# A bound on the indices of every indirect gather in a relational graph layer

## The chip, the cores and the metric

The kernel runs on one core of a Trainium2 chip. The metric is the device time of one execution in microseconds. The engines are TensorE (PE), VectorE (DVE), ScalarE (ACT), GpSimd (POOL) and SyncE (SP). Each has a sequencer that reads its instructions in order; in profile rows a name that ends in q (POOLq, SPq) is that sequencer's own work, such as register settings, branches, semaphores and DMA issues.

## The reference

There are 12,500 nodes with 64 features, 200,000 edges sorted by target node, and 64 relation types. Each edge takes the feature row of its source node, scales it by the edge's weight and sends it through its relation's 64 x 64 matrix to its target. A residual branch and two normalisations follow.

```
W   = einsum('rb,bio->rio', comp, basis)
msg = node_feats[src] * norm
s   = segment_sum(msg, etype * N + dst, num_segments=R * N).reshape(R, N, -1)
h   = relu(einsum('rni,rio->no', s, W) + bias)
y   = h + relu(node_feats @ res_w.T + res_b)
z   = (y - mean(y)) * rsqrt(var(y) + eps) * gamma + beta     # over the nodes
out = layernorm(x + z, axis=-1)
```

## The kernel before

Edges are handled in tiles of 128. The first 520 tiles are "direct": the kernel gathers the source node's row of x for each edge and multiplies by the relation's matrix afterwards. The other 1,043 tiles are read from a table in device memory that holds x times W for every node and every relation (message_table, 98 tiles of 128 nodes, 64 rows of 64 values per node, so 802,816 rows).

In the first stage PE computes the table, ACT (L646) and DVE (L835) copy it from PSUM into y_stage, and SP stores it (L328, store_tile). Beside that POOL gathers the direct rows (L397, gather_direct): 104 batches of 5 gathers, each of 128 rows, into a ring of six buffers in h_arena. SP stores each batch to x_direct (L333, store_direct), between two tiles of the table, in a fixed order; POOL waits for that store before it fills the same buffer again. After the last batch POOL waits until the whole table is stored (L406), reads two flags (L303, L304) and branches (L445).

In the second stage POOL gathers 128 rows of the table for each remaining tile (L439, gather_table), four tiles to a group, in straight-line code. PE sums the four tiles of a group into a window of nodes (L503), DVE adds the window to the result (L903). The direct tiles are summed between the groups, eight to a turn (PE L527, L541; ACT L690, L692, L701; DVE L910, L918, L925, L930, L941). Before group n POOL waits only for the sum of group n - 4, whose slots it will overwrite. A tail of about 96 us follows with the residual sum, the statistics and the normalisations.

Both kinds of gather are indirect DMAs issued by POOL: the source row of each of the 128 destination partitions is an int32 index that lies in SBUF (direct_src or row_index). An indirect DMA may be given a largest legal index. The kernel before gives none. The last gather of all has 64 rows in place of 128.

Of the kernel before, what the change touches and what calls it, by code (L numbers as in the profile page):

```python
# [34 lines left out]
N_NODES = 12500  # L35
N_EDGES = 200000
F = 64
RELS = 64
# [65 lines left out]
def gnn_program(nc, x_rows, x2T, src_cols, type_cols, dst_cols, dst_flat, weight_cols, basis2, compT,  # L104
# [5 lines left out]
    with ctx:  # L110
# [189 lines left out]
        def modes(engine):  # L300

            engine.wait_ge(flag_ready, 1)
            group_span = engine.value_load(span_max[0:1, 0:1], min_val=0, max_val=N_NODES)  # L303
            direct_span = engine.value_load(span_max[0:1, 1:2], min_val=0, max_val=2 * N_NODES)  # L304
            return group_span, direct_span
# [63 lines left out]
        @block.gpsimd  # L369
        def _(pool):  # L370
            nc.gpsimd.iota(node_iota[:, :], [[1, WIDE]], base=0, channel_multiplier=0,
                           allow_small_or_imprecise_dtypes=True).then_inc(constants, 1)
            nc.gpsimd.iota(key_iota[:, :], [[1, 2], [RELS, NARROW], [2, REL_PAIRS]], base=0, channel_multiplier=0,
                           allow_small_or_imprecise_dtypes=True).then_inc(constants, 1)
            nc.gpsimd.memset(combine[:, :], 0.0).then_inc(constants, 1)
            nc.gpsimd.memset(identity[:, :], 0.0).then_inc(constants, 1)
            nc.gpsimd.memset(ones[:, :], 1.0).then_inc(constants, 1)
            nc.gpsimd.memset(eps_col[:, :], BN_EPS).then_inc(constants, 1)
            pool.wait_ge(constants, 7)

            nc.gpsimd.affine_select(out=identity[:, :], in_=identity[:, :], compare_op=ALU.not_equal, fill=1.0,
                                    base=0, pattern=[[-1, F]], channel_multiplier=1).then_inc(constants, 1)
            nc.gpsimd.affine_select(out=combine[:, :], in_=combine[:, :], compare_op=ALU.not_equal, fill=1.0,
                                    base=-F, pattern=[[-1, F]], channel_multiplier=1).then_inc(constants, 1)

            def gather_direct(b):
                s = b % RING
                if b == 0:
                    pool.wait_ge(s_direct_first, 16)
                elif b * BATCH == FIRST_COLUMNS:  # L390
                    pool.wait_ge(s_direct_src, 16)
                if b >= RING:
                    pool.wait_ge(direct_stored[s], 16 * (b // RING))
                pool.sem_inc(wait_carrier, 1)
                for k in range(BATCH):
                    t = b * BATCH + k
                    pool.indirect_dma_start(  # L397
                        out=direct_rows[:, s, k, :], out_offset=None, in_=x_rows,
                        in_offset=bass.IndirectOffsetOnAxis(ap=direct_src[:, t:t + 1], axis=0),
                    ).then_inc(direct_gathered[s], 16)  # L400

            for b in range(BATCHES):
                gather_direct(b)

            for s in range(2 * UNITS):
                pool.wait_ge(stored[s], 16 * (NODE_TILES // 2))  # L406

            def gather(slot, rows=P):
                pool.indirect_dma_start(
                    out=gathered_rows[0:rows, slot, :], out_offset=None, in_=table,  # L410
                    in_offset=bass.IndirectOffsetOnAxis(ap=index_slot[0:rows, slot:slot + 1], axis=0),
                ).then_inc(gathered[slot], 16)

            def gather_groups(first, turns):
                with pool.Fori(0, turns) as i:
                    for q in range(QUADS):

                        pool.wait_ge(index_ready, QUADS * i + q + 1)
                        pool.sem_inc(wait_carrier, 1)
                        for k in range(GROUP):  # L420
                            gather(q * GROUP + k)
                for n in range(turns * QUADS, GROUPS - first):
                    pool.wait_ge(index_ready, n + 1)
                    for k in range(GROUP):
                        tile = (first + n) * GROUP + k
                        if tile < EDGE_TILES:
                            gather(n % QUADS * GROUP + k, P if tile < EDGE_TILES - 1 else LAST_TILE_ROWS)

            def gather_table():
                for n in range(GROUPS - FIRST_GROUP):  # L430
                    if n >= QUADS:
                        pool.wait_ge(window_summed, n - QUADS + 1)
                    pool.sem_inc(wait_carrier, 1)
                    for k in range(GROUP):
                        tile = (FIRST_GROUP + n) * GROUP + k
                        slot = n % QUADS * GROUP + k
                        rows = P if tile < EDGE_TILES - 1 else LAST_TILE_ROWS
                        if tile < EDGE_TILES:
                            pool.indirect_dma_start(  # L439
                                out=gathered_rows[0:rows, slot, :], out_offset=None, in_=table,  # L440
                                in_offset=bass.IndirectOffsetOnAxis(ap=row_index[0:rows, tile:tile + 1], axis=0),
                            ).then_inc(gathered[slot], 16)

            group_span, direct_span = modes(pool)
            with pool.If((group_span < WINDOW) & (direct_span < NARROW)):  # L445
                gather_table()
            with pool.Else():
                gather_groups(0, ALL_TURNS)

            pool.wait_ge(h_done, 1)  # L450

            pool.wait_ge(res_free, RES_CHUNKS + 1)
            for c, (c0, m) in enumerate(CHUNKS):
                if c % 3 != 0:
                    pool.wait_ge(relu_ready, c + 1)
                    nc.gpsimd.tensor_tensor(xT[0:F, c0:c0 + m], hT[:, c0:c0 + m], xT[0:F, c0:c0 + m],
                                            ALU.add).then_inc(y_ready_pool, 1)

            for b, (_, m, k) in enumerate(BLOCKS):
                if b % 2 == 1:  # L460
                    s = b % ZS
                    pool.wait_ge(inverse_ready, b + 1)
                    z = z_buf[0:m, s, 0:k * F].rearrange("p (k f) -> p k f", k=k)
                    nc.gpsimd.tensor_tensor(z, z, deviation[0:m, s, 1, 0:k].unsqueeze(2).broadcast_to([m, k, F]),
                                            ALU.mult).then_inc(z_ready_odd, 1)
# [719 lines left out]
```

## Time and profile before

| | us |
|---|---|
| median of 3 runs | 2133.97 |
| lowest, highest | 2132.52, 2139.61 |
| the profiled execution | 2139.76 |
| its span, first to last instruction | 2137.9 |
| mean granted TensorE clock in it | 0.864 of full speed |

Everything read from the trace is of the one profiled execution. A row of a group gives line, engine, operation, what it writes and reads and how many there are, then the busy time and the mean duration of one, then the idle time of the engine just before these instructions and what ended it. "Issue" is time in which the engine waited for nothing that the profile shows.

### The profile page before, as it was taken

To read this page: it belongs to the slowest core of one execution; us is meant where nothing else is said; L and a number is where in the kernel's file an instruction comes from. 1 tells how busy PE (TensorE), PEld (TensorE's weight loads), DVE (VectorE), ACT (ScalarE), POOL (GpSimd) and SP (SyncE) were. 2 spreads that over 40 slices of the span, in tenths; PEclk is the share of its full clock that TensorE was granted. 3 is DMA by queue.
4 is the path that set the end of the run, shared out by engine and by line. 5 is a ranking of instruction groups with operands and counts; after the bars stand their busy time and mean duration, and the time that the engine had idled before them with its cause. 6 is when DMAs were issued, how large, how long until landed. Compare 5 with 4: busy or idle time off the path is not lost.

```text
span 2137.9 us, 42610 instructions
## 1 busy us (share of the span) xinstructions
PE 1568.1 (73%) x12063; PEld 1046.1 (49%) x12112; DVE 1253.2 (59%) x3942; ACT 661.2 (31%) x1105; POOL 1568.8 (73%) x1597
## 2 busy tenths in 40 slices
PE   5898899999970767776776667776777777677738
PEld 2333333333320556655565555555555565565528
DVE  6666766665551555565655556555555656665564
ACT  4333333333330323233332323333232333333242
POOL 6577777777777777777777777777777777777751
PEclk8999999999995788779779897889888778978869
DMA  9999999999992111111111111111111111111101
GB/s 336 334 409 396 399 401 400 400 400 398 400 399 78 39 38 38 38 38 38 38 39 38 37 39 37 38 38 39 38 37 38 38 38 38 38 38 37 36 6 60
DMA packets 163354, 308.06 MB, mean 144 GB/s; under 512 B 38532, under 2 KB 85579, under 8 KB 162989
## 3 DMA queue, kind: packets, MB, share of 16 engines
q1 hardware_dynamic: 111825, 255.66, 30.8%
q0 software_dynamic: 50016, 51.30, 12.2%
q10 hardware_dynamic: 1482, 0.79, 0.1%
q14 instruction: 25, 0.20, 0.0%
q8 instruction: 6, 0.10, 0.0%
HBM read 81.84 MB, written 225.77 MB: 144 GB/s over the span
## 4 chain that ended last, share of the span: by engine, by line
POOL 46%; issue 23%; SPq 15%; PE 5%; DMA 5%; DVE 4%; ACT 0%; ACTq 0%; DVEq 0%; POOLq 0%
POOL gathered_rows L439 43%; SPq L328 12%; DMA message_table<-y_stage 4%; SPq L333 3%; POOL h_arena L397 3%; PE psum L605 2%; PE psum L489 1%; PE psum L488 1%; PE psum L490 1%; DVE y_stage L1079 1%; DMA row_index<-src_cols 1%; DVE xT L1065 0%; DMA x_direct<-h_arena 0%; DVE y_stage L835 0%; PE psum L541 0%
## 5 line engine op out<-in xcount | busy, mean ns | idle before, releaser
L439 POOL DMA_INDIRECT gathered_rows<-message_table,row_index x1043 | 1039.3, 996 | 317.9 <-issue 317.5
L503 PE MATMUL psum<-y_stage,gathered_rows 128*64 128x128 f32 x2086 | 454.8, 325 | 442.9 <-DMA gathered_rows<-message_table,row_index 381.8
L397 POOL DMA_INDIRECT h_arena<-x_rows,direct_src x520 | 498.3, 958 | 183.3 <-issue 150.2
L503 PEld LDWEIGHTS psum<-y_stage,gathered_rows 128*64 128x64 f32 x2086 | 254.2, 156 | 624.0 <-DMA gathered_rows<-message_table,row_index 527.9
L701 ACT COPY y_stage<-psum 128x512 f32<-128x512 f32 x260 | 267.4, 1029 | 319.7 <-PE psum L541 319.7
L835 DVE COPY y_stage<-psum 128x1024 f32<-128x1024 f32 x196 | 239.6, 1225 | 190.8 <-DMA message_table<-y_stage 134.2
L646 ACT COPY y_stage<-psum 128x1024 f32<-128x1024 f32 x196 | 198.2, 1012 | 401.9 <-DMA message_table<-y_stage 330.0
L541 PE MATMUL psum<-y_stage,w_pairs 128*64 128x64 f32 x4160 | 320.5, 247 | 0.2 <-ACT y_stage L701 0.2
L541 PEld LDWEIGHTS psum<-y_stage,w_pairs 128*64 128x64 f32 x4160 | 319.5, 163 | 0.8 <-ACT y_stage L701 0.4
L489 PE MATMUL psum<-w_mid,x_hm 128*128 128x512 bf16 x784 | 300.4, 383 | 25.4 <-DVE x_hl L817 14.4
L488 PE MATMUL psum<-w_lowhigh,x_hl 128*128 128x512 bf16 x735 | 281.9, 384 | 48.7 <-DVE y_stage L835 20.0
L490 PE MATMUL psum<-w_high,x_hm 128*128 128x512 bf16 x784 | 300.1, 383 | 0.0
L527 PE MATMUL psum<-y_stage 128*64 128x256 bf16 x3120 | 297.5, 307 | 1.6 <-DVE y_stage L930 0.7
L903 DVE TENSOR_TENSOR h_arena<-h_arena,psum 64x128 f32 x261 | 72.9, 279 | 382.8 <-PE psum L503 382.8
L888 DVE TENSOR_SCALAR y_stage<-node_iota,dst_key,weight 128x128 f32<-128x128 f32 x1044 | 295.7, 349 | 0.5 <-DVE h_arena L871 0.5
L918 DVE TENSOR_SCALAR y_stage<-key_iota,direct_key 128x512 bf16<-128x512 f32 x520 | 251.3, 506 | 0.0
L527 PEld LDWEIGHTS psum<-y_stage 128*64 128x64 bf16 x3120 | 217.3, 123 | 13.5 <-issue 9.2
L488 PEld LDWEIGHTS psum<-w_lowhigh,x_hl 128*128 128x128 bf16 x784 | 76.4, 97 | 240.5 <-issue 127.3
L690 ACT CAST y_stage<-y_stage 128x128 bf16<-128x128 f32 x260 | 78.4, 301 | 241.7 <-DVE y_stage L910 241.7
L941 DVE TENSOR_TENSOR h_arena<-h_arena,psum 64x8 f32 x520 | 78.0, 150 | 93.0 <-PE psum L541 92.1
L692 ACT CAST y_stage<-y_stage 128x128 bf16<-128x128 f32 x260 | 77.4, 298 | 164.8 <-DVE y_stage L925 164.8
L490 PEld LDWEIGHTS psum<-w_high,x_hm 128*128 128x128 bf16 x784 | 77.1, 98 | 94.8 <-issue 3.7
(88 smaller groups left out, 816.9 us busy)
## 6 DMA issues: line engine op xcount, KB each, us to landing
message_table<-y_stage SPq DMA_DIRECT2D x392, 512.0 KB, 9.1
gathered_rows<-message_table,row_index POOLq DMA_INDIRECT x1043, 2.5
x_direct<-h_arena SPq DMA_DIRECT2D x104, 160.0 KB
y_stage<-x_direct SPq DMA_DIRECT2D x260, 64.0 KB, 1.9
h_arena<-x_rows,direct_src POOLq DMA_INDIRECT x520
xT<-x2T SPq DMA_DIRECT2D x1, 6144.0 KB, 30.8
out<-y_stage SPq DMA_DIRECT2D x12, 256.0 KB, 2.0
h_arena<-basis SPq DMA_DIRECT2D x1, 2048.0 KB, 8.4
```

The costliest lines, as they stand in the source:

```text
L328: sp.dma_start(table_tiles[2 * i + t, :, u * UNIT:(u + 1) * UNIT], stage(t, u)).then_inc(stored[t * UNITS + u], 16)
L397: pool.indirect_dma_start(out=direct_rows[:, s, k, :], out_offset=None, in_=x_rows, in_offset=bass.IndirectOffsetOnAxis(ap=direct_src[:, t ...
L439: pool.indirect_dma_start(out=gathered_rows[0:rows, slot, :], out_offset=None, in_=table, in_offset=bass.IndirectOffsetOnAxis(ap=row_index ...
L488: nc.tensor.matmul(psum[:, at], x_hl[:, t, :], w_lowhigh[:, at], start=True, stop=False)
L489: nc.tensor.matmul(psum[:, at], x_hm[:, t, :], w_mid[:, at], start=False, stop=False)
L490: last = nc.tensor.matmul(psum[:, at], x_hm[:, t, :], w_high[:, at], start=False, stop=True)
L503: last = nc.tensor.matmul(psum[0:F, q * BANK:q * BANK + width], gathered_rows[0:rows, slot, :], rhs(k, rows), start=(k == 0), stop=(k == t ...
L527: last = nc.tensor.matmul(psum[parity * F:(parity + 1) * F, bank + j * half:bank + (j + 1) * half], parts[:, part, q % 2, j * F:(j + 1) * ...
L541: last = nc.tensor.matmul(psum[0:F, 6 * BANK:6 * BANK + DIRECT_PER_TURN * NARROW], w_pairs[:, r, :], pair_sums[:, r, :], start=(r == 0), s ...
L701: nc.scalar.copy(pair_sums[:, :, q * columns:(q + 1) * columns].rearrange("p r (j n) -> p j n r", j=PAIR), psum[:, bank:bank + BANK].rearr ...
L888: last = nc.vector.tensor_scalar(select[:, s, k, :], node_iota[:, 0:WINDOW], dst_key[:, bass.ds(t, 1)], weight[:, bass.ds(t, 1)], ALU.is_e ...
L918: last = nc.vector.tensor_scalar(pair_select[:, q % 2, j, :], key_iota[:, :], direct_key[:, bass.ds(n * PAIR + j, 1)], None, ALU.is_equal)
```

## The change

Both calls that gather on the branch which runs are given a bound: the largest row number of x (12,499) for the direct gathers, and 799,999 for those from the table. The indices of this input never exceed it, so the data that move are the same. The call on the other branch (L409) stays as it was. An index over the bound would count as an error.

```diff
@@ -397,6 +397,7 @@
                     pool.indirect_dma_start(
                         out=direct_rows[:, s, k, :], out_offset=None, in_=x_rows,
                         in_offset=bass.IndirectOffsetOnAxis(ap=direct_src[:, t:t + 1], axis=0),
+                        bounds_check=N_NODES - 1,
                     ).then_inc(direct_gathered[s], 16)
@@ -439,6 +440,7 @@
                             pool.indirect_dma_start(
                                 out=gathered_rows[0:rows, slot, :], out_offset=None, in_=table,
                                 in_offset=bass.IndirectOffsetOnAxis(ap=row_index[0:rows, tile:tile + 1], axis=0),
+                                bounds_check=N_NODES * RELS - 1,
                             ).then_inc(gathered[slot], 16)
```

In the built program the bound is no constant inside the gather. Ahead of each of the 1,563 gathers stands one more instruction of POOL's sequencer, which sets a register to the bound, and the gather names that register as one more operand. Nothing else differs: the other engines' programs, the waits, the order of the gathers and what they read and write are the same.

## Rows read from the trace of the kernel before

**Rows 1.** The page: busy time, share of the span and instructions of each engine.
```profile
PE 1568.1 (73%) x12063; PEld 1046.1 (49%) x12112; DVE 1253.2 (59%) x3942; ACT 661.2 (31%) x1105; POOL 1568.8 (73%) x1597
```

**Rows 2.** The page: the chain that ended last, by engine.
```profile
POOL 46%; issue 23%; SPq 15%; PE 5%; DMA 5%; DVE 4%; ACT 0%; ACTq 0%; DVEq 0%; POOLq 0%
```

**Rows 3.** The page: the two groups of gathers.
```profile
L439 POOL DMA_INDIRECT gathered_rows<-message_table,row_index x1043 | 1039.3, 996 | 317.9 <-issue 317.5
...
L397 POOL DMA_INDIRECT h_arena<-x_rows,direct_src x520 | 498.3, 958 | 183.3 <-issue 150.2
```

**Rows 4.** Line L397 from 109 us on: duration ns min/median/max, first and last start.
```profile
L397 POOL DMA_INDIRECT h_arena<-x_rows,direct_src x460: 940/944/1397, 108.3 to 683.6; - x154
```

**Rows 5.** Timeline of ACT, two copies of one tile of the table and the last.
```profile
608.34 1.01 ACT L646 COPY y_stage<-psum 128x1024 f32<-128x1024 f32 x1 [2.20 <-DMA message_table<-y_stage]
...
614.46 1.01 ACT L646 COPY y_stage<-psum 128x1024 f32<-128x1024 f32 x1 [2.31 <-DMA message_table<-y_stage]
...
635.75 1.01 ACT L646 COPY y_stage<-psum 128x1024 f32<-128x1024 f32 x1 [2.04 <-DMA message_table<-y_stage]
```

**Rows 6.** Windows: us, busy (x) of PE, PEld, DVE, ACT, POOL; clock, DMA share, GB/s.
```profile
200.00:400.00 200.00, 182.87 (x794) 75.05 (x810) 131.23 (x237) 67.17 (x67) 151.22 (x161) 0.99 1.02 400
...
1500.00:2040.00 540.00, 387.69 (x3791) 309.59 (x3791) 320.11 (x1247) 167.14 (x338) 413.53 (x416) 0.83 0.19 37
```

**Rows 7.** Waits of SP's queue for gathered direct rows.
```profile
SPq L333 <- DMA h_arena<-x_rows,direct_src: 42.6, 8, 6.0
```

**Rows 8.** Timeline of POOL: start, duration, idle before; where the stages meet.
```profile
683.60 0.94 POOL L397 DMA_INDIRECT h_arena<-x_rows,direct_src  x1 [0.30 <-issue]
684.85 0.94 POOL L439 DMA_INDIRECT gathered_rows<-message_table,row_index  x1 [0.30 <-issue]
```

**Rows 9.** Groups by line, POOL alone, up to 109 us and from 109 us on.
```profile
L397 POOL DMA_INDIRECT h_arena<-x_rows,direct_src x61 | 63.0, 1033 | 43.3 <-DMA x_direct<-h_arena 18.1 <-issue 17.9 <-DMA direct_src<-src_cols 7.3
...
L397 POOL DMA_INDIRECT h_arena<-x_rows,direct_src x460 | 436.3, 948 | 141.1 <-issue 132.3 <-DMA x_direct<-h_arena 8.9
```

**Rows 10.** Register settings: POOL's at L383, SP's at L328.
```profile
L383 POOLq MOVE  x1: 29/29/29, 2.5 to 2.5; - x1
...
L328 SPq MOVE message_table<-y_stage x384: 29/29/38, 52.3 to 638.3; - x192
```

**Rows 11.** The chain in order of time: start, us, what; SP's setting up of one store.
```profile
302.04 0.05 SPq L328
302.09 0.04 issue
302.16 0.03 issue
302.19 0.99 SPq L328
```

**Rows 12.** Lines L303, L304 and L445 on POOL's sequencer: duration min/median/max, first and last start.
```profile
L303 POOLq TENSOR_LOAD <-span_max x1: 503/503/503, 669.9 to 669.9; - x1
...
L304 POOLq TENSOR_LOAD <-span_max x1: 300/300/300, 670.7 to 670.7; - x1
...
L445 POOLq COMPARE_BRANCH  x2: 38/39/40, 671.5 to 2026.0; - x2
```

**Rows 13.** Line L439: duration ns min/median/max, first and last start.
```profile
L439 POOL DMA_INDIRECT gathered_rows<-message_table,row_index x1043: 903/947/1992, 684.8 to 2040.8; - x174
```

**Rows 14.** Line L394, 9 to 17.5 us: the marker at the head of each batch.
```profile
L394 POOLq EVENT_SEMAPHORE  x4: 17/17/17, 9.4 to 16.9; - x4
```

**Rows 15.** Timeline of POOL: the last two gathers, of 128 and of 64 rows.
```profile
2039.54 0.94 POOL L439 DMA_INDIRECT gathered_rows<-message_table,row_index  x1 [0.30 <-issue]
2040.79 0.90 POOL L439 DMA_INDIRECT gathered_rows<-message_table,row_index  x1 [0.30 <-issue]
```

## The prediction

> **What bounds the kernel now.** The busy shares come first, and they mislead a little: PE and POOL both stand at 73% [rows 1], so neither looks like a wall. The chain of waits decides: POOL holds 46% of it and "issue" another 23% [rows 2]. The two groups of gathers tell what that issue time is. The 1,043 table gathers are busy 1039.3 us and idle 317.9 us before them, nearly all of it issue, and the 520 direct ones 498.3 and 183.3 [rows 3]. So 0.30 us stands ahead of every gather, whatever surrounds it. One gather of 944 ns, the median of the direct ones [rows 4], makes with its 0.30 us a pitch of 1.25 us, and POOL runs at that pitch from 108 us to 2041.7 us with almost no other pause.
>
> Is something else equally late? In the first stage a tile of the table takes 6.12 us (two copies of ACT one tile apart, 608.34 and 614.46 [rows 5]), while a batch of five gathers takes 5 x 1.25 = 6.24 us. The DMA engines are full there (share 1.02) beside POOL's 161 gathers in 200 us [rows 6], but the table is done first: ACT's last copy starts at 635.75 [rows 5], SP then waits eight times, 42.6 us in all, for direct rows [rows 7], and POOL goes on to 684.5 [rows 8]. In the second stage PE is busy 387.7 of 540 us and DVE 320.1 [rows 6]; both have room. Every nanosecond on a gather is therefore paid, and the tail behind the last gather is untouched.
>
> **How many gathers count.** Up to 109 us POOL waited 18.1 us for ring buffers to come free (and 7.3 us for the first indices), so a small addition to the first 60 gathers goes into those waits. From 108 us on the direct gathers, 460 of them, waited only 8.9 us in all for buffers [rows 9], and most of that lies within the 0.30 us that each has anyway. That makes 460 + 1,043 = 1,503 gathers on the path. One nanosecond per gather is 1.5 us of time.
>
> **Part 1, the register setting.** 1,563 settings are added on POOL's sequencer. One costs 29 ns there, and 29 ns 384 times on SP [rows 10]. With the pauses around it, the bound is SP's stretch from the end of its address arithmetic to the issue, 302.09 to 302.19, 0.10 us, which holds one setting; 0.04 of that is a pause that stands there in any case [rows 11]. So 0.03 to 0.06 us, if it were on the path, which is 44 to 90 us. I cost it at nothing, for this reason. POOL's sequencer passes the branch behind the last table gather at 2026.0 [rows 12], and the last of those gathers starts on the engine at 2040.8 [rows 13]: it is 14.8 us ahead, twelve gathers. Before the queue fills, it passes four batch markers between 9.4 and 16.9 us [rows 14], 15 gathers in 7.5 us, 0.50 us each. Against a pitch of 1.25 us it has 0.75 us to spare per gather, and takes 0.03 to 0.06. The strongest row is the meeting of the stages: the sequencer does two loads of 503 and 300 ns and a branch there [rows 12], and the engine's pause between the two gathers is still 0.30 us [rows 8]. The cover is gone only if naming a register makes the sequencer hold the gather until the queue ahead is empty.
>
> **Part 2, the bound in the gather itself.** This is the term that no row shows, since no gather before carries a bound. The work belongs to the engine's own 944 ns, which nothing hides. The rows that come nearest are the last two gathers: 128 rows take 0.94 us and 64 rows 0.90 [rows 15], which is the least of its line, 903 ns [rows 13]; the usual one takes 944 [rows 4]. So 41 ns for 64 rows, 0.64 ns per row, 82 ns for everything that is done per row in a full gather; the other 860 ns are the same whatever the number of rows. A comparison with a bound is a part of the per-row work and cannot be a large one: the index is already read and turned into an address. I take a quarter of those 82 ns, **20 ns**; the bounds are nothing (the comparison runs in the shadow of something slower, or is made already against a default) and half, 41 ns. 1,503 x 20 ns = 30 us; 1,503 x 41 ns = 62 us.
>
> One rule of the notes speaks for more. The Trainium skill (GPSIMD Engine Reference, Performance pitfalls for Q7 kernels) puts a compare-and-select at 2.03 cycles an element on these cores, 1.03 when unrolled by two. At the 1.2 GHz that the skill's first page (Trainium Kernel Development and Optimization, NeuronCore Architecture) gives GpSimd, that is an estimate of 110 to 217 ns for 128 indices. The trace does not agree so far: at 0.64 ns a row, all of the per-row work takes less than one such cycle [rows 13, 15].
>
> **Part 3, what moves with it.** The data, the semaphores and the order are the same. A batch then takes 6.34 us in place of 6.24, so SP waits longer for direct rows between the table's tiles, and the table is done some us later, still more than 30 us ahead of POOL. A table gather takes 996 ns on average against a median of 947 [rows 3, 13], some 50 ns that depend on what the other engines do at that moment. A longer pitch shifts this; I cost it at nothing and keep it for the lower side.
>
> **The sum** is made against the profiled execution, 2139.8 us (span 2137.9 and 1.9 around it): 2139.8 + 30 = 2169.8. That execution lies 5.8 us over the median of the runs, so the predicted median is 2134 + 30 = **2164 us**.
>
> **Rivals.**
>
> A, the forecast: the bound costs each gather 4 to 41 ns. 2140 to 2196 us. For it: the work is on POOL's engine, whose every nanosecond counts. Against it: 860 of 944 ns do not depend on the rows, and there may be slack inside.
>
> B, the bound is free, or the change adds nothing that is not done already: the gather compares with some largest index in any case, and the register only replaces a default. Then each gather stays at 944 ns. It decides below 4.3 ns a gather, since 0.3% of 2134 us, about what a measurement of this kernel can tell from no change, is 6.4 us and 6.4 / 1,503 = 4.3 ns. 2128 to 2140 us, most likely 2134. This is the side on which the kernel is not slower. For it: durations of 944 ns repeat to a few ns, which looks like a fixed sequence with one slow member.
>
> C, the setting or the handing over of the register is on the path after all: the pause of 0.30 us grows by 0.03 to 0.06 us. 2178 to 2224 us. Against it stand the twelve gathers of lead.
>
> D, the bound is tested row by row outside the present per-row work, so that this work doubles or triples: 82 to 164 ns a gather, 1,503 x 82 to 164 ns = 123 to 246 us, 2257 to 2380 us. This is the mechanism of the skill's rule above. The same case takes in the loss of the lead, where the sequencer's 0.50 us comes on top of each gather; that would be 752 us more.
>
> E, faster: with no cost of its own the bound shifts the pitch so that POOL meets less of what stretches 944 to 996 ns in the table gathers. 1,043 x 52 ns = 54 us is all that is there; half of it gives 2107 us. I know of no row that makes a shift go this way rather than the other.
>
> **How the numbers follow.** Chances: A 0.45, B 0.30, C 0.10, D 0.08, E 0.07. The predicted time is A's, 2164 us. The range leaves out D and E (0.15) and takes in the bounds of A, B and C: from 2126 to 2230 us. Slower by over 0.3%: A, C and D, 0.63. Within: B, 0.30. Faster: E, 0.07.
>
> **What would show it.** In the profile after, L398 or its neighbour (direct) and L440 (table) should show a median some 20 ns over 944 and 947, with the idle time before them still 0.30 us each. A median of 944 says B. A pause of 0.33 to 0.36 us says C. A median over 1,020 ns says D. The branch behind the last gather should still be passed 14 to 15 us before that gather starts; if not, the lead is lost. The 64-row gather tells how the cost scales: with half the addition of a full one, it is per row; with the same, it is fixed work per gather, and my reason for its size is wrong even if the total fits. The end of POOL's first stage should move by 460 x 20 ns = 9 us, from 684.5 to 694, and the tail from the start of the last gather to the end should stay at 97 us. The prediction fails as a whole if the time of a gather is not what changes.

## The result and the profile after

| | before | after |
|---|---|---|
| median of 4 runs | 2133.24 us | 2227.95 us |
| lowest, highest | 2132.12, 2139.61 | 2225.41, 2228.70 |
| span of the profiled execution | 2137.9 | 2226.0 |

The table has one execution of the kernel before that the earlier table lacks. The kernel is slower by 94.7 us; the ratio is 1.0435, with a 95% interval from 1.0413 to 1.0458. The direction and the range (2126 to 2230 us) of the prediction hold, its number does not: 30 us were forecast. That the range holds is luck, as is told below. The two profiled executions differ by 88.1 us, since the one of before lay 6.5 us over its median.

The page of the changed kernel, busy time and the chain by engine, beside [rows 1] and [rows 2]:

```profile
PE 1585.6 (71%) x12112; PEld 1054.4 (47%) x12112; DVE 1247.1 (56%) x3942; ACT 661.5 (30%) x1105; POOL 1658.0 (74%) x1597
...
POOL 50%; issue 34%; SPq 5%; PE 4%; DVE 3%; DMA 2%; POOLq 2%; ACT 0%; DVEq 0%
...
L440 POOL DMA_INDIRECT gathered_rows<-message_table,row_index x1043 | 1093.8, 1049 | 317.9 <-issue 317.6
...
L397 POOL DMA_INDIRECT h_arena<-x_rows,direct_src x520 | 533.1, 1025 | 181.2 <-issue 162.7
```

POOL's busy time grew by 89.2 us with the same 1,597 instructions. Against [rows 3] the table gathers went from 996 to 1049 ns on average and the direct ones from 958 to 1025; the idle time before the table gathers is 317.9 us in both, so the pause of 0.30 us did not change. The whole difference lies inside the gathers.

The two gathers of the changed kernel, with the register settings of POOL's sequencer and the branch behind the last gather (min/median/max ns, first and last start; the branch has its first pass between the stages):

```profile
L397 POOLq MOVE  x520: 29/29/29, 9.3 to 700.2; - x174
L397 POOL DMA_INDIRECT h_arena<-x_rows,direct_src x520: 1004/1010/2081, 10.2 to 716.3; - x174
...
L440 POOLq MOVE  x1043: 29/29/29, 703.6 to 2111.7; - x174
L440 POOL DMA_INDIRECT gathered_rows<-message_table,row_index x1043: 961/1011/1938, 717.6 to 2127.9; - x174
...
L447 POOLq COMPARE_BRANCH  x2: 38/39/40, 703.5 to 2112.5; - x2
```

The median of a direct gather is 1010 ns where it was 944 [rows 4], of a table gather 1011 where it was 947 [rows 13]: 64 to 66 ns more. The 1,563 settings are there, 29 ns each. The last of them starts at 2111.7 and the last gather at 2127.9: the sequencer still runs 16 us ahead. It passes the branch at 2112.5, 15.4 us before that gather, where it was 14.8. The minimum of L440 is again the gather of 64 rows, 961 ns against 903.

The timeline of POOL in the changed kernel, where the stages meet and at the last two gathers, beside [rows 8] and [rows 15]:

```profile
716.25 1.01 POOL L397 DMA_INDIRECT h_arena<-x_rows,direct_src  x1 [0.30 <-issue]
717.57 1.01 POOL L440 DMA_INDIRECT gathered_rows<-message_table,row_index  x1 [0.30 <-issue]
...
2126.63 1.01 POOL L440 DMA_INDIRECT gathered_rows<-message_table,row_index  x1 [0.30 <-issue]
2127.94 0.96 POOL L440 DMA_INDIRECT gathered_rows<-message_table,row_index  x1 [0.30 <-issue]
```

So the 88.1 us come in three parts. The first stage ends 32.7 us later (717.57 against 684.85). From the first table gather to the last it takes 1410.4 us where it took 1355.9, 54.4 more. The rest is 1.0 us in the tail.

The first stage shows one thing more, in the waits of SP's queue:

```profile
SPq L333 <- DMA h_arena<-x_rows,direct_src: 188.6, 64, 6.4
```

Before, SP waited 8 times, 42.6 us, for direct rows [rows 7]; now 64 times, 188.6 us. The stores of the table, which had a pace of their own (6.12 us a tile against POOL's 6.24 a batch), are now paced by it too. ACT's last copy of the table starts 20 us later than in [rows 5], still 61 us before the first table gather:

```profile
656.19 1.01 ACT L648 COPY y_stage<-psum 128x1024 f32<-128x1024 f32 x1 [1.58 <-DMA message_table<-y_stage]
```

### The profile page after: what moved, and what is told of

Read it like the earlier page. It is cut to its first block, busy times and chain, and to the rows that moved or that the text cites. A ratio compares the mean times of both kernels' runs of the same rounds, so it can differ in the third digit from the quotient of the medians.

```text
span 2226.0 us, 44222 instructions
## 1 busy us (share of the span) xinstructions
PE 1585.6 (71%) x12112; PEld 1054.4 (47%) x12112; DVE 1247.1 (56%) x3942; ACT 661.5 (30%) x1105; POOL 1658.0 (74%) x1597
## 4 chain that ended last, share of the span: by engine, by line
POOL 50%; issue 34%; SPq 5%; PE 4%; DVE 3%; DMA 2%; POOLq 2%; ACT 0%; DVEq 0%
POOL gathered_rows L440 34%; POOL h_arena L397 16%; SPq L328 4%; PE psum L607 2%; POOLq L440 1%; SPq L333 1%; DMA message_table<-y_stage 1%; DVE y_stage L1081 1%; DMA row_index<-src_cols 1%; PE psum L490 1%; PE psum L492 1%; PE psum L491 1%; POOLq L397 0%; DVE xT L1067 0%; PE psum L543 0%
## 5 line engine op out<-in xcount | busy, mean ns | idle before, releaser
L440 POOL DMA_INDIRECT gathered_rows<-message_table,row_index x1043 | 1093.8, 1049 | 317.9 <-issue 317.6
L505 PE MATMUL psum<-y_stage,gathered_rows 128*64 128x128 f32 x2086 | 464.9, 330 | 500.3 <-DMA gathered_rows<-message_table,row_index 410.3
L397 POOL DMA_INDIRECT h_arena<-x_rows,direct_src x520 | 533.1, 1025 | 181.2 <-issue 162.7
L490 PE MATMUL psum<-w_lowhigh,x_hl 128*128 128x512 bf16 x784 | 300.5, 383 | 85.8 <-DVE x_hl L819 30.9
L529 PE MATMUL psum<-y_stage 128*64 128x256 bf16 x3120 | 314.3, 313 | 3.3 <-issue 2.2
L890 DVE TENSOR_SCALAR y_stage<-node_iota,dst_key,weight 128x128 f32<-128x128 f32 x1044 | 300.5, 353 | 0.5 <-DVE h_arena L873 0.5
L920 DVE TENSOR_SCALAR y_stage<-key_iota,direct_key 128x512 bf16<-128x512 f32 x520 | 241.8, 487 | 0.0
L529 PEld LDWEIGHTS psum<-y_stage 128*64 128x64 bf16 x3120 | 229.5, 126 | 7.5 <-issue 4.8
L943 DVE TENSOR_TENSOR h_arena<-h_arena,psum 64x8 f32 x520 | 83.1, 160 | 95.0 <-PE psum L543 94.1
```

The lines of the kernel that those rows point to most:

```text
L397: pool.indirect_dma_start(out=direct_rows[:, s, k, :], out_offset=None, in_=x_rows, in_offset=bass.IndirectOffsetOnAxis(ap=direct_src[:, t ...
L440: pool.indirect_dma_start(out=gathered_rows[0:rows, slot, :], out_offset=None, in_=table, in_offset=bass.IndirectOffsetOnAxis(ap=row_index ...
L490: nc.tensor.matmul(psum[:, at], x_hl[:, t, :], w_lowhigh[:, at], start=True, stop=False)
L505: last = nc.tensor.matmul(psum[0:F, q * BANK:q * BANK + width], gathered_rows[0:rows, slot, :], rhs(k, rows), start=(k == 0), stop=(k == t ...
L529: last = nc.tensor.matmul(psum[parity * F:(parity + 1) * F, bank + j * half:bank + (j + 1) * half], parts[:, part, q % 2, j * F:(j + 1) * ...
L890: last = nc.vector.tensor_scalar(select[:, s, k, :], node_iota[:, 0:WINDOW], dst_key[:, bass.ds(t, 1)], weight[:, bass.ds(t, 1)], ALU.is_e ...
```

## The experiments

Each run is compared with executions of the kernel before that were taken beside it; their median was 2136.10 us for the first four runs, 2138.19 for the probe, e5 and e6, 2138.80 for e8, e9 and e10, and 2137.81 for the last two.

**Which gathers, and do the two additions make the whole?** Each of the two bounds alone.

```diff
 e1_direct_only, against the changed kernel
-                                bounds_check=N_NODES * RELS - 1,
 e2_table_only, against the changed kernel
-                        bounds_check=N_NODES - 1,
```

> Only the 520 direct gathers carry the bound. Theory 1 (the check lengthens each gather by 66 ns on POOL's engine, and the 460 direct gathers from 108 us on are on the path): 460 x 66 ns = 30 us slower, about 2165 us; direct gathers at a median of 1010 ns, table gathers at 944 to 947; idle time before each still 0.30 us. Theory 2 (the register setting on the sequencer costs, not the check): the same sum by chance, but then the idle time before the gathers grows and their duration does not. Theory 3 (something global, such as where the longer POOL program lies or how it is fetched): not proportional to the number of bounded gathers; the table gathers would be longer too.

> Only the 1,043 table gathers carry the bound. Theory 1: 1,043 x 66 ns = 69 us if nothing is taken back, 54 us if the stretching of table gathers by other engines shrinks as it did between before and after (mean excess over the median 49 to 39 ns); 2188 to 2203 us. With the run that bounds only the direct ones the two additions should make the 94.7 us of the full change, within 5 us. Theory 3: the two don't add up.

Direct gathers alone: 2169.71 against 2136.10 us, ratio 1.0159 (1.0142 to 1.0176), 33.6 us. Table gathers alone: 2198.11 us, 1.0287 (1.0270 to 1.0305), 62.0 us. Together 95.6, where the full change has 94.7. In each, only the gathers that carry the bound are longer; the first rows are of the kernel with direct bounds, the others of the one with table bounds:

```profile
L440 POOL DMA_INDIRECT gathered_rows<-message_table,row_index x1043 | 1035.8, 993 | 317.9 <-issue 317.3 <-PE psum L504 0.6
L397 POOL DMA_INDIRECT h_arena<-x_rows,direct_src x520 | 534.2, 1027 | 179.4 <-issue 162.4 <-DMA x_direct<-h_arena 17.0
```

```profile
L439 POOL DMA_INDIRECT gathered_rows<-message_table,row_index x1043 | 1101.1, 1056 | 317.9 <-issue 316.6 <-PE psum L504 1.2
L397 POOL DMA_INDIRECT h_arena<-x_rows,direct_src x520 | 499.1, 960 | 182.7 <-issue 149.4 <-DMA x_direct<-h_arena 26.1 <-DMA direct_src<-src_cols 7.2
```

The gathers without a bound stay at 993 and 960 ns, so nothing global is at work. The cost goes with the bounded gather.

**The register setting or the check?** One run adds work to the sequencer and no bound, the other keeps the bounds and takes the settings away.

```diff
 e3_two_signals, against the kernel before, ahead of both gathers
+                    pool.sem_inc(wait_carrier, 1)
+                    pool.sem_inc(wait_carrier, 1)
 e4_one_setting, against the changed kernel
+            bound = pool.alloc_register("bound")
+            pool.reg_mov(bound, N_NODES - 1)
...
-                        bounds_check=N_NODES - 1,
+                        bounds_check=bound,
...
+                pool.reg_mov(bound, N_NODES * RELS - 1)
...
-                                bounds_check=N_NODES * RELS - 1,
+                                bounds_check=bound,
```

> No bound. Two semaphore increments of 17 ns each are put ahead of each of the 1,563 gathers on POOL's sequencer, more sequencer work than the register setting of 29 ns. Theory 1 (the sequencer's work is hidden behind twelve queued gathers): no change, 2134 us within 0.3%, durations of 944 ns, idle time 0.30 us. Theory 2 (an instruction more on the sequencer per gather costs): at least 1,503 x 0.034 us = 51 us slower, idle time before the gathers above 0.33 us.

> Both kinds of gather carry the bound, read from one register that is set once before the direct gathers and once before the table gathers, so the 1,563 settings are gone and the check is there. Theory 1: as the changed kernel, 2228 us within 0.3%, median durations of 1010 ns. Theory 2: as the kernel before, 2134 us, 944 ns.

Two signals: 2137.04 us, ratio 1.0002 (0.9992 to 1.0012). Two more sequencer instructions per gather cost nothing that can be measured. One setting: 2231.37 us, ratio 1.0440 (1.0421 to 1.0458), the same as the full change. In the group lines of both, first two signals, then one setting, the pause before the gathers is unchanged, and only the kernel with the check has the longer gathers (before: 996 and 958 ns [rows 3]):

```profile
L443 POOL DMA_INDIRECT gathered_rows<-message_table,row_index x1043 | 1035.0, 992 | 317.9 <-issue 317.6 <-PE psum L507 0.3
L399 POOL DMA_INDIRECT h_arena<-x_rows,direct_src x520 | 498.6, 959 | 183.0 <-issue 155.8 <-DMA x_direct<-h_arena 27.2
```

```profile
L443 POOL DMA_INDIRECT gathered_rows<-message_table,row_index x1043 | 1098.9, 1054 | 317.8 <-issue 317.2 <-PE psum L508 0.6
L399 POOL DMA_INDIRECT h_arena<-x_rows,direct_src x520 | 534.2, 1027 | 180.2 <-issue 155.5 <-DMA x_direct<-h_arena 17.7 <-DMA direct_src<-src_cols 7.0
```

The settings are free; the check costs all of it. How much sequencer work is being hidden is seen before the queue fills, in the markers at the head of the first four batches (15 gathers), first in the kernel with two signals, then in the changed one:

```profile
L394 POOLq EVENT_SEMAPHORE  x4: 17/17/17, 9.3 to 19.6; - x4
```

```profile
L394 POOLq EVENT_SEMAPHORE  x4: 17/17/17, 9.2 to 17.8; - x4
```

That is 0.69 and 0.57 us a gather in place of 0.50 [rows 14], all below the pitch of 1.25 us. The setting takes 0.07 us of the sequencer, a little over my 0.03 to 0.06, and is hidden.

**What inside the gather?** 96 extra gathers in the quiet moment between the stages; only the number of rows and the kind of bound differ. All are read from one execution, six gathers of each kind. The first three lines of the addition, the others alike:

```diff
+                for s in range(0, 6):
+                    pool.indirect_dma_start(out=spare[s // 32][0:128, s % 32, :], out_offset=None, in_=x_rows, in_offset=where(ap=direct_src[0:128, s:s + 1], axis=0)).then_inc(probed, 16)
+                for s in range(6, 12):
+                    pool.indirect_dma_start(out=spare[s // 32][0:128, s % 32, :], out_offset=None, in_=x_rows, in_offset=where(ap=direct_src[0:128, s:s + 1], axis=0), bounds_check=last).then_inc(probed, 16)
+                for s in range(12, 18):
+                    pool.indirect_dma_start(out=spare[s // 32][0:128, s % 32, :], out_offset=None, in_=x_rows, in_offset=where(ap=direct_src[0:128, s:s + 1], axis=0), bounds_check=last, oob_is_err=False).then_inc(probed, 16)
```

> The kernel before, with 96 extra gathers from x put between POOL's two stages, when the table is stored and little else runs: six each of 128, 96, 64, 32 and 16 rows, without a bound, with a bound whose breach is an error, and with a bound whose breach is skipped; and six of 128 rows whose bound is in a register set once. Their rows land in storage that is no longer used. From the last gather of 64 rows, 903 ns without and 961 with the bound: theory 1a (fixed work per gather plus a little per row): the bound adds 66 ns at 128 rows, 62 at 96, 58 at 64, 54 at 32, 52 at 16. Rival 1b (a comparison row by row): 66, 49, 33, 16, 8. An added 66 ns at 128 rows with the shared register too. If skipping and error differ, the report of a breach has a price of its own; theory 1a has no view on that, the likelier is no difference. The time itself grows by about 96 x 1.25 = 120 us and tells nothing.

The lines of the probe: no bound, error, skip at 128 rows (L438, L440, L442), at 96 the first two (L444, L446), at 64 and 16 all three (L450 to L454, L462 to L466), at 32 none and skip (L456, L460), and the shared register at 128 (L468):

```profile
L438 POOL DMA_INDIRECT w_high<-x_rows,direct_src x6: 942/944/945, 684.2 to 690.5; - x6
L440 POOL DMA_INDIRECT w_high<-x_rows,direct_src x6: 1010/1010/1030, 691.7 to 698.3; - x6
L442 POOL DMA_INDIRECT w_high<-x_rows,direct_src x6: 992/997/1007, 699.6 to 706.2; - x6
L444 POOL DMA_INDIRECT w_high<-x_rows,direct_src x6: 905/914/934, 707.5 to 713.6; - x6
L446 POOL DMA_INDIRECT w_high<-x_rows,direct_src x6: 967/968/999, 714.8 to 721.2; - x6
L450 POOL DMA_INDIRECT w_mid<-x_rows,direct_src x6: 897/904/914, 730.0 to 736.1; - x6
L452 POOL DMA_INDIRECT w_mid<-x_rows,direct_src x6: 943/954/977, 737.3 to 743.6; - x6
L454 POOL DMA_INDIRECT w_mid<-x_rows,direct_src x6: 932/942/952, 744.9 to 751.1; - x6
L456 POOL DMA_INDIRECT w_mid<-x_rows,direct_src x6: 857/864/872, 752.3 to 758.2; - x6
L460 POOL DMA_INDIRECT w_lowhigh<-x_rows,direct_src x6: 900/904/912, 766.7 to 772.8; - x6
L462 POOL DMA_INDIRECT w_lowhigh<-x_rows,direct_src x6: 837/841/852, 774.0 to 779.7; - x6
L464 POOL DMA_INDIRECT w_lowhigh<-x_rows,direct_src x6: 892/892/902, 780.8 to 786.9; - x6
L466 POOL DMA_INDIRECT w_lowhigh<-x_rows,direct_src x6: 875/880/887, 788.0 to 794.0; - x6
L468 POOL DMA_INDIRECT w_lowhigh<-x_rows,direct_src x6: 1006/1010/1041, 795.2 to 801.8; - x6
```

The bound with an error adds 51 ns at 16 rows, 50 at 64, 54 at 96 and 66 at 128. Eight times the rows add only 15 ns to its price. A comparison row by row would have added 8 ns at 16 rows and 33 at 64, and is out. The bound is nearly all fixed work per gather, some 50 ns, with a step of 12 ns between 96 and 128 rows. What makes the step the runs do not show. I had expected the per-row part to be spread evenly; it is not. The shared register gives the same 1010 ns. A breach that is skipped is cheaper than one that is an error: 53 ns at 128 rows, 38 to 40 at fewer.

**Does that saving reach the kernel?**

```diff
 e10_skip, against the changed kernel
-                        bounds_check=N_NODES - 1,
+                        bounds_check=N_NODES - 1, oob_is_err=False,
-                                bounds_check=N_NODES * RELS - 1,
+                                bounds_check=N_NODES * RELS - 1, oob_is_err=False,
```

> The changed kernel with both bounds set so that a breach is skipped instead of being an error. From the probe (944, 1010 and 997 ns at 128 rows): 13 ns a gather less than the changed kernel, direct gathers at a median of 997 ns, 1,503 x 53 ns = 80 us over the kernel before instead of 94.7, so about 2214 us. Rival (the probe's quiet stretch doesn't carry over): as the changed kernel, 2228 us.

2209.85 against 2138.80 us, ratio 1.0330 (1.0310 to 1.0351), 71 us over the kernel before, where 80 were expected. It carries over: the interval is clear of that of the full change. The medians in the kernel are 1000 ns, 10 to 11 below the error form, not 13:

```profile
L397 POOL DMA_INDIRECT h_arena<-x_rows,direct_src x520: 994/1000/1696, 10.0 to 708.9; - x174
L440 POOL DMA_INDIRECT gathered_rows<-message_table,row_index x1043: 951/1000/1878, 710.2 to 2113.6; - x174
```

No index breaks the bound in any run, so this is the price of the two forms when nothing is skipped or reported.

**Where do the table gathers give some of it back?** A bound of 66 ns on 1,503 gathers is 99 us, and the table gathers' mean grew by 53 ns only. Before, it lay 49 ns over the median [rows 3, 13], after 38 (1049 against 1011). I tried to find what stretches them: first the two subtractions of VectorE for the direct tiles.

```diff
 e5_one_input (kernel before), e6_one_input_bound (changed kernel)
-                nc.vector.tensor_tensor(scaled_rem[:, q % 2, :], scaled[:, q % 2, :], parts[:, 0, q % 2, :],
-                                        ALU.subtract).then_inc(pair_rem, 1)
+                nc.vector.tensor_scalar(scaled_rem[:, q % 2, :], scaled[:, q % 2, :], 0.0, None,
+                                        ALU.mult).then_inc(pair_rem, 1)
...
-                nc.vector.tensor_tensor(parts[:, 2, q % 2, :], scaled_rem[:, q % 2, :], parts[:, 1, q % 2, :],
-                                        ALU.subtract).then_inc(pair_low, 1)
+                nc.vector.tensor_scalar(parts[:, 2, q % 2, :], scaled_rem[:, q % 2, :], 0.0, None,
+                                        ALU.mult).then_inc(pair_low, 1)
 e8_scalar_operand, e9_scalar_operand_bound: in both of these
-                nc.vector.tensor_scalar(scaled_rem[:, q % 2, :], scaled[:, q % 2, :], 0.0, None,
+                nc.vector.tensor_scalar(scaled_rem[:, q % 2, :], scaled[:, q % 2, :], eps_col[:, 0:1], None,
...
-                nc.vector.tensor_scalar(parts[:, 2, q % 2, :], scaled_rem[:, q % 2, :], 0.0, None,
+                nc.vector.tensor_scalar(parts[:, 2, q % 2, :], scaled_rem[:, q % 2, :], eps_col[:, 0:1], None,
```

> No bound. The two subtractions of VectorE that read two operands from SBUF (the remainder after the high part, and after the middle part, of the direct tiles) are replaced by operations that read one; the middle and low parts are zero, which leaves that precision out. Theory: these two stretch POOL's table gathers, whose mean lies 49 ns over their median. Without them the mean falls by 30 to 45 ns, 1,043 x that = 31 to 47 us, so 2089 to 2105 us. Rival (the stretching comes from other work): mean stays at 996 ns and the time within 0.3% of 2136.

> The same two replacements (middle and low parts left out) in the changed kernel. If the 12 us that the full change lacks against 1,503 x 66 ns (99 us, where the profile shows 88) were given back because the longer pitch meets fewer of these two operations, the bound now costs the whole 66 ns in each table gather: 97 to 101 us over the kernel with the same replacements and no bound. Rival (the giving back has another source): again 88 to 95 us.

> No bound. As the kernel with one-input operations, but their factor comes from an SBUF column instead of from the instruction (the column is 1e-5, so the middle and low parts come out wrong and that precision is left out). In the rows so far the operations that take their factors from a column (the 1,044 selections) don't go along with longer gathers, while the two replacements with a factor in the instruction did, by most of their overlap. Theory (which form VectorE runs decides whether it stretches a gather): the mean of the table gathers falls from 996 to 955 to 975 ns, 1,043 x 21 to 41 ns = 22 to 43 us faster than the kernel before. Rival (any access of VectorE to SBUF stretches them, whatever its form): mean 990 to 1000 ns, time within 0.3% of before.

> The same replacement (middle and low parts left out) in the changed kernel. Where table gathers are stretched less, the bound should come to its full 66 ns in each of them: 97 to 101 us over the kernel with this replacement and no bound, mean of the table gathers 64 to 67 ns over that one's. Rival: the difference stays at 50 to 60 ns a table gather, so the part given back has nothing to do with the stretching.

Neither forecast came true. Without a bound the replacements give 2141.40 us (ratio 1.0009, 0.9995 to 1.0023) and 2142.24 us (1.0017, 1.0006 to 1.0028), where 22 to 47 us less were expected. The mean of the table gathers is 999 ns with either:

```profile
L439 POOL DMA_INDIRECT gathered_rows<-message_table,row_index x1043 | 1042.1, 999 | 317.8 <-issue 317.5 <-PE psum L503 0.3
```

With the bound they give 2240.33 us (1.0478, 1.0452 to 1.0503) and 2239.71 us (1.0478, 1.0457 to 1.0499), 98.9 and 97.5 us over the runs without. Those totals match the full price of 99 us by chance: the direct gathers' busy time makes 34 and 36 us of them, more than 460 x 66 ns = 30, and the means of the table gathers (1060 and 1056 ns) rise by 61 and 57 ns, not 66. So they don't show that the subtractions take the difference. With the stretching still there in both, these two runs decide nothing about the part given back.

**What does stretch a table gather?** The last two runs leave out selections of VectorE, without a bound; the sums of the tiles concerned come out wrong.

```diff
 e11_one_selection
-                for k in range(GROUP):
+                for k in (GROUP - 1,):
 e12_one_pair_selection
+                if j < PAIR - 1 and not isinstance(n, int):
+                    return
                 last = nc.vector.tensor_scalar(pair_select[:, q % 2, j, :], key_iota[:, :],
```

> No bound. VectorE makes the selection of only one of the four tiles of each group (the other three keep what the storage held, so the sums of the table tiles are wrong): three of four of the 1,044 operations of 349 ns go. The two earlier replacements left the mean of the table gathers at 999 ns, so the stretching isn't made by the subtractions. Theory (any long stretch of back-to-back work on VectorE stretches a gather that ends in it): with 3 x 349 ns less per group of about 5.2 us the mean falls from 996 to 960 to 980 ns, 17 to 38 us faster. Rival (the selections have no part in it): mean 990 to 1000 ns, time within 0.3% of before.

> No bound. VectorE makes only one of the two pair selections of each pair of direct tiles, from the second turn on (the other is left as it was, so the sums of the direct tiles are wrong): half of the 520 operations of 506 ns go. Theory as for the selections: mean of the table gathers 970 to 990 ns, 6 to 27 us faster. Rival: mean 990 to 1000 ns, within 0.3%.

Three of four selections gone: 2118.16 us, ratio 0.9902 (0.9886 to 0.9919). Half of the pair selections gone: 2111.47 us, 0.9876 (0.9859 to 0.9893). The table gathers in the one and the other:

```profile
L439 POOL DMA_INDIRECT gathered_rows<-message_table,row_index x1043 | 1017.2, 975 | 318.0 <-issue 318.0
```

```profile
L439 POOL DMA_INDIRECT gathered_rows<-message_table,row_index x1043 | 1009.4, 968 | 318.0 <-issue 317.7 <-PE psum L503 0.3
```

The mean falls by 21 and 28 ns, 1,043 times which is 22 and 29 us; measured were 19.7 and 26.3. VectorE's long runs of selections do stretch POOL's gathers, and removing work from an engine that is only 59% busy [rows 1] made the kernel faster. Which property of these operations does it (their length, or that they stand back to back) was not separated.

The traces of POOL and VectorE laid side by side say when it happens. Three gathers of the kernel before, and what VectorE ran at that time:

```profile
2035.13 1.20 POOL L439 DMA_INDIRECT gathered_rows<-message_table,row_index  x1 [0.30 <-issue]
2036.63 1.35 POOL L439 DMA_INDIRECT gathered_rows<-message_table,row_index  x1 [0.30 <-issue]
2038.29 0.94 POOL L439 DMA_INDIRECT gathered_rows<-message_table,row_index  x1 [0.30 <-issue]
...
2035.03 0.49 DVE L918 TENSOR_SCALAR y_stage<-key_iota,direct_key 128x512 bf16<-128x512 f32 x1
...
2036.18 1.11 DVE L888 TENSOR_SCALAR y_stage<-node_iota,dst_key,weight 128x128 f32<-128x128 f32 x4
```

The first two start while a selection runs, the third while VectorE is idle. Over all 1,043 table gathers, the 442 that start while VectorE is idle take 945 ns on average and the other 601 take 1034, those under a pair selection (L918) 1124. So the selections do go along with longer gathers, against what the expectation of e8 took from the rows. In the changed kernel 473 start under an idle VectorE, at 1011 ns, and 570 under a busy one, at 1080. A gather that is not stretched pays the whole 66 ns; what is given back lies in the others, which are 31 fewer and are stretched by 69 ns in place of 89. Part of that is the spread between executions: in e3, which has no bound, the stretch is 78 ns, and in e2, which has one, 82.

The same count tells where the replaced operations of e5 went. The gathers that start under L925 and L930 fell from 1019 and 998 ns to 961 and 946, but those under a selection of L888 rose from 1014 to 1054, and the mean stayed. Why the one grew as the other shrank was not settled.

## Why the prediction was right and wrong

**What bounds the kernel: right.** POOL's gathers set the end. What was added to them arrived in the total: 33.6 us for the direct ones, 62.0 for the table ones. The tail moved by 1 us. The first 61 gathers cost next to nothing, as I had it: up to 109 us they are 2.4 us busier and wait 2.0 us less [rows 9]. The 460 behind them grew by 71 ns on average, from 948 to 1019, a little more than the 66 of the median, which makes the 33 us where 460 x 66 ns is 30:

```profile
L397 POOL DMA_INDIRECT h_arena<-x_rows,direct_src x460 | 468.7, 1019 | 140.2 <-issue 138.4 <-DMA x_direct<-h_arena 1.8
```

**The register setting at nothing: right.** The pause stayed at 0.30 us, two extra sequencer instructions cost nothing, and leaving the settings out saved nothing. Rival C, which put 44 to 90 us there, is out, although its upper end, 2224 us, comes close to what was measured. A total alone would not have told the two apart; the duration and the pause do.

**The bound in the gather at 20 ns: wrong, and this is the step that failed.** It measured 66 ns at 128 rows. I took the little that a gather spends per row, 82 ns, and called the comparison a quarter of it, since it "is a part of the per-row work and cannot be a large one". The probe shows that the comparison is hardly part of the per-row work at all: 51 ns are there at 16 rows. The other 860 ns, fixed per gather, stood in the same rows, and I didn't let them set an upper end: new work in such an instruction may be fixed work too, and then the per-row price bounds nothing. My upper end of 41 ns had no reason beyond "half". The test that I had named, the 64-row gather (58 ns more where the full one has 66), shows it in the profile after without any experiment. With 66 ns the sum, 1,503 x 66 = 99 us, would have been 4.5 us over what came.

**The range held by luck.** At 41 ns a gather A ends at 2196 us, and D begins at 82 ns and 2257; the 66 ns that were measured lie between them, where I had put no rival. The range took in 2227.95 us only because of rival C, which reaches 2224 and whose cost the runs show to be nothing.

**The table gathers' stretching at nothing: a small miss.** Their mean grew by 53 ns (60 with table bounds alone), so 6 to 13 ns of the 66 were given back; the mean without any bound is itself 992 to 996 ns, depending on the execution. So rival E's mechanism is there at most at a fifth of the 66 ns that it would have had to outweigh. Fewer gathers start under VectorE's work (570 for 601); why each of these is stretched less was not settled.

**The first stage: only half right.** I had SP wait longer with the table still early; it did, and was ready 61 us ahead, but its stores became paced by POOL (188.6 us of waits), which I had not said. It cost nothing, as POOL ends last.

**The rivals B and D.** B (the bound is free) is out: 944 ns repeated to a few ns, but there was no slack in it that could hide the bound. D (row by row) is out by the probe. The Trainium skill's figure for a compare-and-select (GPSIMD Engine Reference, Performance pitfalls for Q7 kernels) had given an estimate of 110 to 217 ns for 128 indices; the trace disagrees in size, 66 ns, and in growth, 15 ns from 16 to 128 rows.

## What to carry to other kernels

Where one engine issues DMAs back to back, first separate what its sequencer does (hidden while its queue is full; here up to 0.69 us a gather behind a pitch of 1.25) from what the engine does (paid in full, times the number of DMAs). For an option on such an instruction, look at what is fixed per instruction as the scale of its price, not only at what is spent per row: some 50 of 66 ns, 1,503 times, made most of a loss of 4% here. If an index needs a bound and the kernel can live with rows that are silently left out, the form that skips a breach was the cheaper one here (1000 against 1010 ns a gather), and an index that is known to be legal needs none.

## What the runs showed of the hardware that I had not expected

- A gather costs nearly the same for few rows as for many: 841 ns for 16 rows, 944 for 128, with 0.30 us ahead of each.
- A bound adds 66 ns at 128 rows, of which some 50 are fixed; in the form that skips a breach it adds 53, of which some 39 are fixed.
- The selections of VectorE, which share no data with the gathers in flight, stretch these: with half of the 506 ns operations gone, the mean of 1,043 gathers fell from 996 to 968 ns. A gather that starts while VectorE is idle takes 945 ns, one that starts while it works 1034.
